# Attention and channel-mixing block on one core: means of x and x1 by centred weights, key mix by two weight matrices for both sequences, a new order of the work

### What is the reference?

```python
def layernorm(x):                                   # over the 128 channels
    m, v = mean(x), var(x)
    return (x - m) / sqrt(v + 1e-5)

def attention(x):                                   # 16 heads of 8 channels
    q, k, v = split(x @ W_qkv + b_qkv)
    s = q @ k.T * 8 ** -0.5                         # per head
    p = softmax(where(mask, s, -inf))               # position t sees t, t-1, t-2, t-4, ... t-256
    return (p @ v) @ W_proj + b_proj

def ffn(x):
    x_prev = x moved by one position, zero at the front
    xr = mu_r * x + (1 - mu_r) * x_prev
    xk = mu_k * x + (1 - mu_k) * x_prev
    return sigmoid(xr @ W_r.T) * (square(relu(xk @ W_k.T)) @ W_v.T)

x = x + layernorm(attention(layernorm(x)))          # ln1 inside, ln3 outside; the sum is x1
x = x + layernorm(ffn(layernorm(x)))                # ln2 inside, ln4 outside
```

### Which lines change?

- The weights of queries, keys and values are multiplied by the centring matrix (identity minus 1/128) once, on TensorE. From the second pair on, ln1 only scales x by its reciprocal deviation, and the centred weights take out the mean. The first pair still uses the plain weights and a shift.
- The same is done for the four mixing matrices (gate and keys, current and previous position), so ln2 only scales x1.
- The key mix of sequence 1 was a scaled copy on ACT (`scaled_x1`), three operations on DVE (`mix`) and one matmul of 512 columns. It is now done as for sequence 0: one matmul of 512 columns and three of 512 columns together. `scaled_x1`, `mix` and the tiles `xm1` and `xk1` are gone.
- POOL makes no shifts for ln1 and ln2 (but for the first pair).
- The transposes of the mixing weights move behind the first pair's scores; the two centring matmuls and their copies follow there, ahead of the first exponentials in ACT's list. Fewer `keep_clock` matmuls are issued.
- The lists of all engines are in a new order. In the slot, score products run further ahead: two more chunks of f's sequence 0 are made a slot earlier, and all scores of sequence 1 are summed at the head of the next slot.

```diff
-        moving = ("ln1", "ln2", "ln4")
+        moving = ("ln4",)
@@ POOL
+            nc.gpsimd.tensor_scalar(center[:, :], ident2[:, 0:P], -1.0 / C, None, ALU.add).then_inc(center_ready, 1)
...
@@ POOL, coef2
                 nc.gpsimd.tensor_tensor(rstd["ln2"][:, s, :], var["ln2"][:, s, :], minus_half[:, s, :], ALU.pow)\
-                  .then_inc(rstd_ready["ln2"], 1)
-                pool.wait_ge(rstd_ready["ln2"], nth(pair, s))
-                nc.gpsimd.tensor_tensor(shift["ln2"][:, s, :], negm1[par][:, s, :], rstd["ln2"][:, s, :], ALU.mult)\
                   .then_inc(coef_ready["ln2"], 1)
@@ ACT
                 nc.scalar.activation(wv_t[:, :], ff_ps[:, 2, :], ACT.Copy)
-                nc.scalar.activation(wk_t[:, :], ff_ps[:, 1, :], ACT.Copy)
...
+            def keep_centred_weights():
+
+                act.wait_ge(centred_ps, 1)
+                nc.scalar.activation(w_centred[:, :].rearrange("p (n c) -> p n c", c=C), ff_ps[:, 0:3, :], ACT.Copy)\
+                  .then_inc(centred_ready, 1)
+
+            def keep_centred_ffn_weights():
+
+                act.wait_ge(ffn_centred_ps, 1)
+                nc.scalar.activation(w_mix[:, :, :], ff_ps[:, :, :], ACT.Copy).then_inc(ffn_centred, 1)
...
-            def scaled_x1(pair):
-
-                act.wait_ge(xn2T_ps, nth(pair, 1))
-                nc.scalar.activation(xm1[:, 2:2 + T], at_ps[1][:, :, :].rearrange("p j t -> p (j t)"), ACT.Copy,
-                                     scale=one_minus_mu[:, 1:2]).then_inc(xm_ready, 1)
@@ ACT, begin
                 values(first, 0)
+                values(first, 1)
                 prepare_ffn_weights()
+                keep_centred_ffn_weights()
+                keep_centred_weights()
                 exponentials(first, 0)
-                values(first, 1)
+                normalize_x(second, 0)
                 exponentials(first, 1)
-                normalize_x(second, 0)
...
@@ ACT, slot
             def slot(f, b, c):
                 gate_tanh(c, 0)
-                transposed_x1(c, 1)
+                gate_tanh(c, 1)
+                normalize_x(f, 0)
                 transposed_probabilities(b, 0)
...
                 variance2(b, 0)
                 attention_out(b, 1)
+                normalize_x1(b, 0)
+                variance3(b, 1)
                 normalize_ffn(c, 1)
-                variance3(b, 1)
-                normalize_x1(b, 0)
+                transposed_x1(b, 0)
                 variance2(b, 1)
-                transposed_x1(b, 0)
+                values(f, 1)
                 exponentials(f, 0)
-                values(f, 1)
+                normalize_x1(b, 1)
                 exponentials(f, 1)
-                normalize_x1(b, 1)
                 relu_squared(b, 0)
-                scaled_x1(b)
+                transposed_x1(b, 1)
@@ DVE, slot
             def slot(f, b, c):
-                score_products(b, 0, 2)
-                score_products(b, 0, 0)
                 statistics_x(f, 0)
                 residual1(c, 0)
+                score_products(b, 1, 1)
+                score_products(b, 1, 0)
                 score_products(b, 1, 2)
-                score_products(b, 1, 0)
-                score_products(b, 1, 1)
                 residual1(c, 1)
...
                 gate(c, 0)
-                mix(c)
+                statistics_u(c, 0)
+                value_products(b, 0, 0)
                 value_products(b, 0, 1)
-                value_products(b, 0, 0)
+                value_products(b, 1, 0)
                 value_products(b, 1, 1)
-                statistics_u(c, 0)
-                value_products(b, 1, 0)
+                score_products(f, 0, 1)
+                score_products(f, 0, 2)
+                score_products(f, 0, 0)
                 gate(c, 1)
                 statistics_u(c, 1)
-                score_products(f, 0, 1)
@@ PE
+            def centre_ffn_weights():
+                pe.wait_ge(center_ready, 1)
+                pe.wait_ge(uncentred_ready, 1)
+                nc.tensor.matmul(ff_ps[:, :, :], center[:, :], w_uncentred[:, :, :], start=True, stop=True).then_inc(ffn_centred_ps, 1)
+
+            def centre_qkv_weights():
+                pe.wait_ge(center_ready, 1)
+                pe.wait_ge(ffn_centred, 1)
+                nc.tensor.matmul(ff_ps[:, 0:3, :], center[:, :], w_qkv[:, :], start=True, stop=True).then_inc(centred_ps, 1)
...
             def ffn_keys(pair, s):
-                if s:
-                    pe.wait_ge(xk_ready, pairs(pair))
-                    nc.tensor.matmul(ff_ps[:, :, :], wk_t[:, :], xk1[:, :], start=True, stop=True).then_inc(kk_ps, 1)
-                    return
                 pe.wait_ge(xe_ready, nth(pair, s))
@@ PE, slot
             def slot(f, b, c):
+                scores(b, 0, 0, 3)
+                transpose_x1(c, 0)
+                scores(b, 1, 0, 2)
+                scores(b, 1, 1, 1)
+                scores(b, 1, 2, 3, final=True)
                 pe.wait_ge(k_ready, nth(b, 1))
                 values(b, 1)
-                transpose_x1(c, 0)
...
-                scores(f, 0, 0, 3)
+                scores(f, 0, 1, 1)
                 project(b, 1)
-                scores(f, 0, 1, 1)
                 scores(f, 0, 2, 2)
-                scores(f, 1, 0, 2)
-                scores(f, 1, 2, 2)
-                scores(f, 1, 1, 3, final=True)
```

More of the change, by code:

```diff
@@ L82, in attention_ffn_block @@
         w_qkv = sb("w_qkv", [C, 3 * C])
+        center = sb("center", [P, P])
+        w_centred = sb("w_centred", [C, 3 * C])
         w_proj = sb("w_proj", [C, C])
         w_ffn = sb("w_ffn", [C, 3, C])
-        wr_cur, wr_prev = sb("wr_cur", [C, C]), sb("wr_prev", [C, C])
-        wk_cur, wk_prev = sb("wk_cur", [C, C]), sb("wk_prev", [C, C])
-        wk_t = sb("wk_t", [C, C])
+        w_uncentred, w_mix = sb("w_uncentred", [C, 4, C]), sb("w_mix", [C, 4, C])
+        wr_cur, wr_prev, wk_cur, wk_prev = (w_mix[:, n, :] for n in range(4))
         wv_t = sb("wv_t", [C, C])
@@ L364, in begin @@
                 normalize_probabilities(first, 1)
+                value_products(first, 0, 4)
                 value_products(first, 0, 5)
-                value_products(first, 0, 3)
-                value_products(first, 0, 1)
-                value_products(first, 0, 4)
                 value_products(first, 0, 2)
                 value_products(first, 0, 0)
+                value_products(first, 0, 1)
+                value_products(first, 0, 3)
                 value_products(first, 1, 5)
-                value_products(first, 1, 0)
                 value_products(first, 1, 1)
-                value_products(first, 1, 2)
-                coef3(first, 0)
                 value_products(first, 1, 4)
                 value_products(first, 1, 3)
+                coef3(first, 0)
+                value_products(first, 1, 2)
+                value_products(first, 1, 0)
                 coef2(first, 0)
+                coef3(first, 1)
+                coef2(first, 1)
+                normalize_probabilities(second, 0)
             def first_score_products(s, chunk):
@@ L544, in begin @@
                 score_products(first, 1, 2, steps=2)
+                statistics_x(second, 0)
                 statistics_x(second, 1)
@@ L550, in begin @@
                 prepare_bias_rows()
+                value_products(first, 0, 0)
                 value_products(first, 0, 1)
-                value_products(first, 0, 0)
+                score_products(second, 0, 1)
+                value_products(first, 1, 1)
+                score_products(second, 0, 2)
+                score_products(second, 0, 0)
                 value_products(first, 1, 0)
-                value_products(first, 1, 1)
-                score_products(second, 0, 1)
             def stats(n, pair, s, src):
@@ L623, in value_products_moved @@
                 value_direct(1, s, PV_POOL[n]).then_inc(pv_dve[s], 1)
[L625 to L634, removed]
             def residual1(pair, s):
@@ L711, in end @@
                 invert_sum(eighth, 1)
-                mix(seventh)
+                value_products(eighth, 0, 0)
+                value_products_moved(0, 3)
+                value_products_moved(0, 4)
+                value_products_moved(0, 5)
                 value_products(eighth, 0, 1)
[L714 to L719, removed]
+                value_products_moved(1, 3)
                 gate(seventh, 0)
                 statistics_u(seventh, 0)
+                value_products_moved(1, 4)
+                value_products(eighth, 1, 1)
                 value_products(eighth, 1, 0)
-                value_products_moved(1, 3)
-                value_products(eighth, 1, 1)
+                value_products_moved(1, 5)
                 residual1(eighth, 0)
@@ L752, in prepare_ffn_weights @@
                 nc.scalar.activation(wv_t[:, :], ff_ps[:, 2, :], ACT.Copy)
-                nc.scalar.activation(wk_t[:, :], ff_ps[:, 1, :], ACT.Copy)
                 act.wait_ge(mu_ready, 1)
```

(112 more changed lines are left out.)

153 lines of the change are left out of this document (68 added, 85 removed).

### What does the profiler show before the change?

One profiled execution on the slowest core, in us unless ns is written; L12 is line 12 of the kernel. 1 busy time (PEld: TensorE's weight loads), 2 busy tenths in 40 slices (PEclk: granted clock), 3 DMA queues, 4 the chain that ended last, 5 costly groups with the idle time before them and its releaser, 6 DMA issues.

```text
span 311.7 us, 6646 instructions
## 1 busy us (share of the span) xinstructions
PE 289.0 (93%) x2213; PEld 225.5 (72%) x2213; DVE 272.1 (87%) x743; ACT 218.8 (70%) x610; POOL 224.2 (72%) x330
## 2 busy tenths in 40 slices
PE   7789999899998999899989999899989999999980
PEld 7456796488857795688749785789658884898770
DVE  5895999989998999989998999899998989697165
ACT  1341725986889679985898678966998578829870
POOL 5363595489966998499857997599839995484631
PEclk9999999999999999999999999999999999999996
DMA  6120030000130003100310013000110011000003
GB/s 168 72 99 1 2 135 3 0 1 2 74 130 0 4 7 130 67 0 0 135 67 0 0 67 124 11 0 0 67 67 0 0 67 67 2 0 2 2 1 135
DMA packets 7218, 13.33 MB, mean 43 GB/s; under 512 B 1312, under 2 KB 2080, under 8 KB 7200
## 3 DMA queue, kind: packets, MB, share of 16 engines
q1 hardware_dynamic: 5216, 8.85, 8.1%
q10 hardware_dynamic: 1984, 4.26, 3.7%
HBM read 4.72 MB, written 4.19 MB: 29 GB/s over the span
## 4 chain that ended last, share of the span: by engine, by line
PE 57%; ACT 29%; DVE 5%; POOL 4%; issue 2%; DMA 1%; DVEq 0%; POOLq 0%; ACTq 0%
PE at_ps L1029 21%; ACT yn L845 5%; ACT xn L854 5%; PE xk_ps L991 5%; ACT xn L767 4%; PE ff_ps L1085 4%; PE q_ps L997 4%; PE sc_ps L1022 4%; ACT un L767 3%; ACT prob L801 3%; PE at_ps L968 3%; PE xk_ps L1002 3%; POOL ln_rstd L401 3%; PE xk_ps L986 2%; PE at_ps L1054 2%; DVE x L642 2%
## 5 line engine op out<-in xcount | busy, mean ns | idle before, releaser
L241 POOL TENSOR_TENSOR pv<-probT,v_sb 128x512 f32<-128x512 f32 (+3 forms) x118 | 98.1, 873 | 6.0 <-ACT probT L805 5.8
L591 DVE SCALAR_TENSOR_TENSOR qk<-q_ps,b_col,k_sb 128x256 f32<-128x256 f32 (+6 forms) x178 | 95.0, 609 | 2.3 <-PE q_ps L997 0.8
L1029 PEld LDWEIGHTS at_ps<-ident,pv 128*128 128x128 f32 x640 | 72.5, 141 | 18.2 <-issue 14.2
L1029 PE MATMUL at_ps<-ident,pv 128*128 128x128 f32 x640 | 79.3, 273 | 0.1
L231 DVE TENSOR_TENSOR pv<-sc_ps,v_sb 128x512 f32<-128x512 f32 (+3 forms) x74 | 43.2, 647 | 0.0
L393 POOL TENSOR_TENSOR ln_rstd<-ln_var,minus_half 128x4 f32<-128x4 f32 x16 | 16.1, 1009 | 33.2 <-ACT xn L854 33.2
L1013 PE MATMUL sc_ps<-qk,head_sum 128*32 128x512 f32 (+1 forms) x384 | 37.8, 526 | 0.0
L420 POOL TENSOR_TENSOR prob<-prob,inv 128x640 f32<-128x640 f32 x16 | 20.5, 1291 | 16.1 <-DVE inv L611 16.1
L854 ACT ACTIVATE xn<-x,negm_c 128x128 f32<-128x128 f32 x64 | 24.9, 391 | 6.9 <-DVE x L642 6.9
L330 POOL TENSOR_TENSOR ln_rstd<-ln_veps,minus_half 128x4 f32<-128x4 f32 (+1 forms) x23 | 27.7, 1204 | 1.8
L845 ACT ACTIVATE yn<-at_ps,eps_share 128x128 f32<-128x128 f32 x64 | 22.6, 364 | 8.8 <-PE at_ps L1054 8.8
(11 more groups left out here) (116 smaller groups left out, 605.2 us busy)
## 6 DMA issues: line engine op xcount, KB each, us to landing
x_sb<-in_L_attn_x SPq DMA_DIRECT2D x16, 256.0 KB, 3.0
x_res<-x_sb ACTq DMA_DIRECT2D x8, 512.0 KB, 2.9
out<-o_sb SPq DMA_DIRECT2D x7, 512.0 KB, 2.8
out<-o_sb SPq DMA_DIRECT2D x2, 256.0 KB, 2.3
w_qkv<-in_L_attn_W_qkv SPq DMA_DIRECT2D x1, 192.0 KB, 4.5
w_proj<-in_L_attn_W_proj SPq DMA_DIRECT2D x1, 64.0 KB, 4.8
bp_all<-in_L_attn_b_proj ACTq DMA_DIRECT2D x1, 64.0 KB, 5.6
w_ffn<-in_L_ffn_W_r SPq DMA_DIRECT2D x1, 64.0 KB, 4.5
```

Of the source, the lines that this page charges most:

```text
L241: last = nc.gpsimd.tensor_tensor(pv[s][:, n, js:js + blocks, :].rearrange("p j (h d) -> p (j h) d", d=DH), probT[s][:, w, jt * H:(jt + blo ...
L591: last = nc.vector.scalar_tensor_tensor(qk[s][:, n, jt, pt], source[:, jt, pt], b_col[:, 0:1], k_sb[s][:, js, ps], ALU.add, ALU.mult)
L1029: done = nc.tensor.matmul(at_ps[s][:, jt, :], pv[s][:, m, js, :], ident2[:, P - a:2 * P - a], start=opens and jt == 0, stop=closes and jt ...
```

### How fast was the old version?

| what | value |
| --- | --- |
| median of three runs | 313.36 us |
| the profiled execution: its own time, its span in the profile | 313.47 us, 311.7 us |
| granted TensorE clock over the span | 0.992 |
| PE busy | 289.0 us (93%) |
| PE weight loads busy | 225.5 us (72%) |
| DVE busy | 272.1 us (87%) |
| ACT busy | 218.8 us (70%) |
| POOL busy | 224.2 us (72%) |
| one normalizing ACTIVATE, 128x128, L767 (four per sequence and norm) | 482 to 490 ns |
| mix (L631) for one pair on DVE: two of 128x128, one of 128x256 | 346, 346 and 476 ns |

### What was expected?

The prediction took each slot as bounded by a chain through TensorE and then ACT, and by TensorE's own work. Its sum: 313.4 - 3 (six slots) + 1 (start) - 2 (end) = 309.4 us, range 305.5 to 313.3.

### Did it help?

New time over old: 1.0137, so slower.

The changed kernel takes 317.60 us, the median of four runs (316.89 to 318.54); the kernel before took 313.36 us. The ratio is 1.0137 with a 95% interval of 1.0103 to 1.0171, so it is slower by 4.2 us. Its runs fall on two values, 316.9 (twice) and 318.3 and 318.5; the profile is of a run of 316.94 us, with a span of 315.0 us against 311.7, and so shows where 3.5 of the 4.2 us come from.

The account below looks back on a forecast made before the run.

Parts of the forecast that it names:

- TensorE gets 0.86 us longer per slot: In TensorE's unbroken stretch of each slot, 512 more columns for sequence 1's key mix were to add 0.86 us.
- The chain through ACT gets 1.2 to 1.4 us shorter: In each slot, two shorter normalizations and the copy of xe moved out were to save 1.2 to 1.4 us.
- The slot becomes 33.7 us, 0.5 us shorter: Each slot was to fall from 34.18 to about 33.7 us, 0.5 us times six, 3 us.
- its own bound: In the slot, TensorE (busy 33.03 us before) can't get below its own work.
- DVE's 1.17 us of mix: In each slot, DVE was to lose 1.17 us of mix work.
- The start costs 1 us: Scores end some 2 us earlier, but first exponentials wait some 5 us instead of 1.65; net cost about 1 us.
- The end gains 2 us: In the last chain, scaled copy and mix leave and two normalizations shrink, about 2 us gained.
- The strongest way to the other side: TensorE alone bounds the slot: 0.86 us more in six slots and a later first softmax give 316 us; slower, chance 0.14.

### Why was the prediction wrong?

The forecast was 309.4 us (305.5 to 313.3), and the kernel took 317.60. The main cause of the measured outcome is the second key matrix. The key mix of sequence 1 by two matrices gives TensorE 512 more float32 columns per pair, 0.86 to 0.89 us in the stretch of a slot in which TensorE has no gap. Made alone in the kernel before, this took 319.35 us instead of 313.34, with the slot at 35.04 us instead of 34.19. With all the other arithmetic of the change in the old order, the kernel took 316.16 us with these columns and 309.35 without those of the previous position. So 6.0 to 6.8 us went to the columns, and 4.0 us came back for all that ACT, DVE and POOL were spared. That is 2.8 of the 4.2 us; the other 1.4 come with the new order.

- **TensorE gets 0.86 us longer per slot: right.** In the old order it was 0.85 and 0.87 us a slot, measured twice.
- **The chain through ACT gets 1.2 to 1.4 us shorter: the step that failed.** In the old order the centred weights gave 0.37 us a slot with the columns, and all the relief together 0.39 without them. What it took away on TensorE was a wait of 0.25 us for the squared keys, and the matmuls behind it went 0.13 us quicker (1.16 and 1.03 us); with that gone TensorE works without a gap from the key mix of sequence 0 to the last addition, 25.6 us with the columns left out, and a shorter list on ACT beside it gives nothing more. In the new order the stretch that leads through ACT, from the copy of the summed values (attT) to the squared keys' matmuls, fell by 0.62 us (12.65 to 12.03). Its second half lost 0.78 us, most of it the copy of the transposed x1 (xe, 0.48 us) and 0.26 us of the normalization. Its first half, where a shorter normalization took the place of ln4's, was to lose 0.35 us and grew by 0.18, as ACT waited 0.54 us for a coefficient from POOL. Some more was lost ahead of it: DVE's residual came later, so ACT was still busy when TensorE finished, for 0.2 us in one slot and 0.7 in the next. The prediction priced the operations that would leave the list, and not whether their inputs would be there earlier.
- **The slot becomes 33.7 us, 0.5 us shorter: it became 0.38 longer.** Five slots, from the second residual of the first to that of the sixth, took 172.87 us against 170.94. The forecast also broke its own bound: TensorE shows as busy for 33.03 us of a slot before, and with 0.86 us more that is 33.89, above the 33.7 that were forecast.
- **DVE's 1.17 us of mix (the sum of scaled current and previous position), named as a relief: worth nothing in a slot.** With mix and scaled copy gone and only the columns added, the slot grew by the full price of the columns.
- **The start costs 1 us: right, 1.3 in the profiled run.** The scores of the first pair end 2.3 us earlier (25.2 and 27.5 us), but the first exponentials stand behind the weight copies on ACT, and DVE waits 2.57 us for them. With the weight work put back in its old place the first slots came 1.75 us earlier, and the kernel took 315.23 us instead of 317.60 (1.7 us less between the lower runs of each). The 25 filler matmuls that went were priced as time alone; what the clock does behind the hole that they leave was put at nothing.
- **The end gains 2 us: it gained nothing.** From the second residual of the sixth slot to the end it is 83.47 us before and 83.56 after. In the old order without the previous position's columns it was 81.15, which is the gain that was forecast, and 83.67 with them: the columns of three more pairs, 2.5 us. The sum charged them to the six slots alone. In the new order the last pair also loses time: DVE waits 3.77 us for the transposed probabilities, which stand behind the key mix of the seventh pair in TensorE's list, and its first projection is done 22.1 us after the second residual of the seventh pair where it was 19.0. No run was made for that part.
- **The strongest way to the other side, 316 us because TensorE alone sets the slot,** had a chance of 0.14. It had the right cause, the columns paid in full. Its number does not follow from its terms: six times 0.86 us and 1 us for the start on 313.4 give 319.6 us, or 317.6 with the 2 us of the end. That the measured time is 317.60 is luck in part, as the slot grew by 0.38 us and not by 0.86, and the end did not gain.

Added up for the profiled runs, the forecast missed by 4.4 us in the five slots (2.5 us less were forecast, 1.9 more came), by 2.6 us in the sixth slot and the end, and by 0.3 us in the start.

The new order by itself is a smaller matter. With the same arithmetic the old order took 316.16 us and the new one 317.60, of which 0.8 us is there in the lower runs (316.9): its slots are 0.10 us shorter, and its start, with the weight work behind the first scores, is 1.4 us longer. It did use up the slack: with the previous position's columns left out the new order gained 0.30 us a slot where the old one gained 0.87, because TensorE then waits for ACT's normalization (0.7 us of weight load idle) and DVE's products of probabilities and values (0.6 us). When DVE's residual was moved ahead of the statistics it had to wait 1.03 us for POOL, and the kernel took 321.79 us.

The other 0.7 us of the new order's cost comes into the median because two of the four runs are some 1.5 us longer (318.3 and 318.5 us). The changed kernel and its three variants, all in the new order, show two such groups; the runs of each of the three variants in the old order lie within 0.6 us. For one of the four, the kernel with the residual moved, the profile is of a run of the upper group. There TensorE stands idle for 2.46 us in the start, and behind that the granted clock is 0.50 for some 3 us, which makes the start 1 us longer. The kernel before keeps TensorE busy there with 25 filler matmuls. The changed kernel has the same hole in its start; its upper runs have a mean granted clock of 0.988 and 0.990 and its lower ones 0.994. That they lose their time in the same place is likely and not shown, as its profile is of a lower run, with the clock at 1.00 behind the hole.

What stays open: no run gave the new order its fillers back. With the weight work put back the hole is 1.83 us, and one run of four was still 1.7 us longer. A kernel with ln1 alone centred and the old key mix was not tried. For ln2 the old mix can't be kept as it is: it multiplies the normalized x1 by mu ahead of the matrix, and a mean that is taken out within the matrix would have to be taken out before mu.

### What carries over to other kernels?

Time moved from ACT, DVE and POOL onto the engine with the unbroken stretch is paid in full, and what it frees elsewhere comes back only as far as it stands in the chain: here 0.87 us paid for 0.39. How little that is stood in the trace before: the relieved operations let TensorE wait for 0.25 us a slot. So price the added work at its full length in every round of the pipeline, the filling and the emptying included. Count a removed operation only after asking whether the inputs of the next one are already there, and hold the forecast against the loaded engine's own busy time plus what is added. One-off weight work is best put where the engine that carries it is waiting anyway, and not ahead of the first link of the chain in an in-order list: here that was worth 1.7 us.

### What did the runs show of the hardware?

- A 128x512 float32 matmul takes 0.86 us of stream at a granted clock of 1.00 (2.4 GHz), and three matmuls of 128, 128 and 256 columns together 0.88 to 0.89; cutting 512 columns into pieces cost 0.02 to 0.03 us.
- The busy share of weight loads did not show the limit. Over the slots after, weight loads were busy for 131.64 of 172.87 us (76%). The Trainium skill, page "Perfetto Trace Analysis", section "Identifying the Most-Contended Engine", takes the busy share of weight loads and the share of peak arithmetic as measures of TensorE's headroom. By the weight loads alone there would be a quarter to spare, and the runs show none in the chain: 0.86 us of columns cost 0.85 to 0.87 us a slot in the old order.
- TensorE's busy time understated what the columns cost: with only the columns added it rose from 165.23 to 168.44 us over the five slots, 0.64 us a slot, where the slot rose by 0.85.
- A hole of 2.46 us in TensorE's work at the start was followed, in the profiled run of the kernel with the residual moved, by a granted clock of 0.50 for some 3 us; in that of the changed kernel, with the same start, the clock stayed at 1.00.
- The same lists do not give equal slots. The five slots of the changed kernel took 34.37, 34.89, 34.39, 34.85 and 34.37 us; the difference is that in how long ACT waited for DVE's residual, 1.76 us in one slot and 2.23 in the next.
